# Accumulating scatters in two expert layers of a decoder

**Trace summary.** How to read it: one execution, slowest core, us unless ns; L and a number is a source line. 1 busy time by engine, 2 the same in 40 slices (tenths; PEclk the granted TensorE clock), 3 DMA queues, 4 the chain that set the end, 5 groups by cost and what they waited for, 6 DMA issues and landing times.

```text
span 1599.8 us, 27670 instructions
## 1 busy us (share of the span) xinstructions
PE 1394.5 (87%) x9268; PEld 1125.9 (70%) x9268; DVE 1104.4 (69%) x2434; ACT 934.8 (58%) x2307; POOL 824.0 (52%) x862
## 2 busy tenths in 40 slices
PE   4778999999999999857999999679898969988891
PEld 3566777777777777645999998345555549888881
DVE  4677776666666666557788964788989944665635
ACT  4666565655655655442788850467777724456653
POOL 3664554444444444433688851386868740254550
PEclk8889999999999999956999999899999987988996
DMA  4100000000000000047466567644343411244574
GB/s 147 38 27 7 28 8 8 2 8 8 2 8 2 8 1 2 1 166 283 148 235 219 212 232 252 248 133 139 122 135 122 145 28 52 93 150 166 183 252 177
DMA packets 52943, 167.85 MB, mean 105 GB/s; under 512 B 13179, under 2 KB 22341, under 8 KB 44997
## 3 DMA queue, kind: packets, MB, share of 16 engines
q1 hardware_dynamic: 45316, 145.63, 26.0%
q0 software_dynamic: 7488, 20.46, 4.0%
HBM read 149.28 MB, written 16.78 MB: 104 GB/s over the span
## 4 chain that ended last, share of the span: by engine, by line
PE 35%; DVE 9%; issue 4%; ACT 4%; POOL 3%; DMA 2%; POOLq 0%; DVEq 0%; SPq 0%; ACTq 0%
PE m_ps L1713 11%; PE m_ps L1736 10%; PE s_yps L2410 2%; DVE s_h L2337 2%; POOL s_hc L2010 2%; PE m_ps L1710 2%; PE m_ps L1731 2%; PE m_ps L1693 1%; PE m_ps L1633 1%; ACT s_dps L2081 1%; DVE s_inp L2231 1%; PE s_jps L2444 1%; PE m_ps L1643 1%; DVE tokens L1600 1%; PE s_jps L2466 1%
## 5 line engine op out<-in xcount | busy, mean ns | idle before, releaser
L306 POOL TENSOR_TENSOR a_pexp<-a_pexp,a_rsum 128x384 f32<-128x384 f32 (+1 forms) x320 | 246.5, 789 | 303.6 <-DVE a_rsum L523 303.6
L396 ACT ACTIVATE a_pexp<-a_ps,a_nmax 128x384 f32<-128x384 f32 (+1 forms) x320 | 181.2, 566 | 171.8 <-DVE a_nmax L519 171.1
L1713 PE MATMUL m_ps<-m_xT,m_w1s 128*128 128x256 f32 x1344 | 212.9, 298 | 21.1 <-issue 16.4
L1736 PE MATMUL m_ps<-m_w2s,m_hs 128*128 128x256 f32 x1344 | 205.9, 291 | 2.4 <-issue 1.4
L1713 PEld LDWEIGHTS m_ps<-m_xT,m_w1s 128*128 128x128 f32 x1344 | 187.8, 203 | 24.4 <-issue 18.6
L519 DVE TENSOR_REDUCE a_nmax<-a_ps 128x1 f32<-128x384 f32 (+1 forms) x320 | 154.1, 523 | 71.1 <-PE a_ps L620 70.1
L1736 PEld LDWEIGHTS m_ps<-m_w2s,m_hs 128*128 128x128 f32 x1344 | 184.2, 199 | 3.7 <-issue 2.9
L2010 POOL TENSOR_TENSOR s_hc<-s_h,s_bc_rows 128x1024 f32<-128x1024 f32 x64 | 151.1, 2363 | 59.3 <-DVE s_h L2337 57.8
L1096 POOL DMA_INDIRECT m_xrow<-table,m_row_from x78 | 80.8, 1036 | 143.4 <-DVE m_row_from L1431 107.2
L2337 DVE TENSOR_TENSOR_SCAN s_h<-s_dps,s_inp 128x512 f32<-128x512 f32 x128 | 149.1, 1207 | 0.0
L636 PE MATMUL a_ps<-a_ident,a_pexp 128*128 128x128 f32 x896 | 144.5, 274 | 3.4 <-ACT a_pT L255 3.0
(11 more groups left out here) (402 smaller groups left out, 3440.7 us busy)
## 6 DMA issues: line engine op xcount, KB each, us to landing
s_bc_rows<-s_bc_table SPq DMA_DIRECT2D x64, 512.0 KB, 3.7
arrived<-in_down SPq DMA_DIRECT2D x29, 1024.0 KB, 7.1
arrived<-in_up SPq DMA_DIRECT2D x23, 1024.0 KB
m_w<-in_up SPq DMA_DIRECT2D x24, 512.0 KB
m_w<-in_down SPq DMA_DIRECT2D x24, 512.0 KB
arrived<-results SPq DMA_DIRECT2D x3, 1024.0 KB, 9.1
m_fin<-results SPq DMA_DIRECT2D x4, 768.0 KB
tokens<-in_x SPq DMA_DIRECT2D x8, 256.0 KB, 6.9
```

Source lines behind the costliest of these rows:

```text
L306: nc.gpsimd.tensor_tensor(pexp[:, r, 0:n], pexp[:, r, 0:n], rsum[:, r:r + 1].to_broadcast([128, n]), ALU.mult).then_inc(normed, 1)
L396: nc.scalar.activation(pexp[:, r, 0:n], ps_s[score_bank(u)][:, 0:n], ACT.Exp, bias=nmax[:, r:r + 1], accum_out=sums[:, r:r + 1]).then_inc( ...
L1713: last = nc.tensor.matmul(ps_hid[ft % RING], w1s[wb][wp][:, k, of], xT[:, j % 2, xp, k, :], start=(k == 0 and wp == 0 and xp == 0), stop=( ...
L1736: last = nc.tensor.matmul(ps_y[j % 2][:, s, :], hs[hp][:, ft % RING, s * 128:(s + 1) * 128], w2s[wb][wp][:, ft, :], start=(ft == 0 and s = ...
```

**Timings so far.**

| what | us |
|---|---|
| median of 3 runs | 1599.33 (1598.03 to 1603.13) |
| the profiled execution's own time | 1601.58 |
| its span | 1599.8 |
| VectorE busy, GpSimd busy | 1104.4, 824.0 |
| scatters of both layers, 78 at L1113, busy | 84.1 |
| first layer's read of `results` issued | 1003.20 |
| second layer's read of `results` issued | 1570.04 |
| pairs of adds at L1600 after it, six parts | 1.42, 1.94, 1.94, 1.94, 1.94, 1.41 |
| last normalisation on ScalarE starts | 1594.54 |

**Computes.**

```python
x = _layernorm(x + _L0_attn_ref(...))
x = _layernorm(x + _L0_xattn_ref(...))
x = _layernorm(x + _L0_ffn_ref(...))      # experts, first layer
x = _layernorm(x + _L1_attn_ref(...))     # state space layer
x = _layernorm(x + _L1_xattn_ref(...))    # linear attention
x = _layernorm(x + _L1_ffn_ref(...))      # experts, second layer

# second expert layer
topv, topi = jax.lax.top_k(probs, TOP_K)
topv = topv / jnp.sum(topv, axis=-1, keepdims=True)
cw = jnp.zeros((T, E), x.dtype).at[jnp.arange(T)[:, None], topi].set(topv)
h = _gelu(jnp.einsum('td,edf->tef', xt, Wu))
y = jnp.einsum('tef,efd->ted', h, Wd)
moe = jnp.einsum('ted,te->td', y, cw)
shared = _gelu(xt @ W1) @ W2
return (shared + moe).reshape(B, S, D)
```

**Modification.** Both choices of a token now add into one row of `results`, in the DMA (`compute_op=ALU.add`). So `results` has T rows and those for empty slots, and the token's number alone gives the row. The first layer's table is filled with zeros in the attention stage, 2048 rows of 1 KB. The second layer's is first filled with `x` after the shared expert's result was added, 2 MB in four transfers that SyncE's queue issues ahead of the weights of the fourth routed tile. Each tile's scatter waits until that of the tile before it has landed, since they may hit the same token; the second layer's first one waits for the fill. The reader of the first layer adds one row per token instead of two; the reader of the second adds nothing and reads the rows straight into `x`. The GpSimd chain that computes the destinations has two instructions less, VectorE's chain ahead of it one less. In the state space layer GpSimd's adds of parts 3 and 4 are half as many, at earlier steps.

```diff
@@ -288,8 +288,9 @@
                 for table in empty:
-                    sp.dma_start(table[0:1, :], zero[:]).then_inc(s_filled, 16)
-                sp.wait_ge(s_filled, 16 * len(empty))
+                    sp.dma_start(table[0:1, :], zero[0:1, :]).then_inc(s_filled, 16)
+                sp.dma_start(sums_of.rearrange("(p t) d -> p t d", p=128), zero[:].unsqueeze(1).to_broadcast([128, ND * B, D])).then_inc(s_filled, 16)
+                sp.wait_ge(s_filled, 16 * len(empty) + 16)
 
@@ -1001,6 +999,7 @@
             by_token = table[1:T + 1, :].rearrange("(p t) d -> p t d", t=TT)
+            result_rows = results[0:T, :].rearrange("(p t) d -> p t d", t=TT)
             for g in range(GROUPS):
@@ -1016,6 +1015,11 @@
             for j in range(TILES_SHARED + 1, TILES):
+                if shared and j == TILES_SHARED + W_BUFS:
+                    for g in range(GROUPS):
+                        t = slice(g * GROUP, (g + 1) * GROUP)
+                        sp.wait_ge(y_shared, t.stop // 2)
+                        sp.dma_start(result_rows[:, t, :], x[:, t, :]).then_inc(s_based, 16)
                 load_weights(j)
@@ -1024,13 +1028,12 @@
                 sp.wait_ge(of, count)
-            result_rows = results[0:2 * T, :].rearrange("(p t n) d -> p t n d", t=TT, n=2)
             if arrivals is not None:
                 for part, done in zip(arrived_parts, arrived_sems):
-                    sp.dma_start(arrived_rows[:, part], result_rows[:, part]).then_inc(done, 16)
+                    sp.dma_start(arrived_rows[:, part, :], result_rows[:, part, :]).then_inc(done, 16)
             else:
                 for n, part in enumerate(PARTS):
-                    sp.dma_start(fin[:, part], result_rows[:, part]).then_inc(s_fin[n], 16)
+                    sp.dma_start(x[:, part, :], result_rows[:, part, :]).then_inc(s_fin[n], 16)
                 for n, part in enumerate(PARTS):
@@ -1055,10 +1058,10 @@
             nc.gpsimd.iota(number[:, 0, :], [[1, TT]], base=1, channel_multiplier=TT, allow_small_or_imprecise_dtypes=True).then_inc(s_gconst, 1)
-            nc.gpsimd.iota(number[:, 1, :], [[-1, TT]], base=-1, channel_multiplier=-TT, allow_small_or_imprecise_dtypes=True).then_inc(s_gconst, 1)
+            nc.gpsimd.iota(number[:, 1, :], [[1, TT]], base=1, channel_multiplier=TT, allow_small_or_imprecise_dtypes=True).then_inc(s_gconst, 1)
             nc.gpsimd.iota(iota_lo[:], [[1, 128]], base=0, channel_multiplier=0, allow_small_or_imprecise_dtypes=True).then_inc(s_gconst, 1)
             nc.gpsimd.iota(iota_hi[:], [[1, COLS]], base=0, channel_multiplier=0, allow_small_or_imprecise_dtypes=True).then_inc(s_gconst, 1)
-            nc.gpsimd.iota(dump[:], [[128, COLS]], base=2 * T + 2, channel_multiplier=1, allow_small_or_imprecise_dtypes=True).then_inc(s_gconst, 1)
+            nc.gpsimd.iota(dump[:], [[128, COLS]], base=T + 1, channel_multiplier=1, allow_small_or_imprecise_dtypes=True).then_inc(s_gconst, 1)
             if b_down is not None:
@@ -1097,21 +1100,23 @@
             def destinations():
-                link(nc.gpsimd.tensor_scalar(row_f[:], ids[:], 0.0, -1.0, ALU.min, ALU.max))
                 link(nc.gpsimd.tensor_scalar(pad[:], rows_f[:], 1.0, None, ALU.min))
...
                 link(nc.gpsimd.tensor_tensor(pad[:], dump[:], pad[:], ALU.subtract))
-                link(nc.gpsimd.tensor_tensor(pad[:], pad[:], row_f[:], ALU.subtract))
-                link(nc.gpsimd.tensor_scalar(row_f[:], rows_f[:], 2.0, -2.0, ALU.mult, ALU.add))
+                link(nc.gpsimd.tensor_scalar(row_f[:], rows_f[:], -1.0, None, ALU.add))
                 link(nc.gpsimd.tensor_tensor(row_f[:], row_f[:], pad[:], ALU.add))
...
                 pool.wait_ge(y_copied, q + 3)
+                if q >= 1:
+                    pool.wait_ge(landed[(j - 1) % Y_BUFS], transfers(j - 1, Y_BUFS))
+                elif shared:
+                    pool.wait_ge(s_based, 16 * GROUPS)
                 for s in range(parts_of(j)):
                     nc.gpsimd.indirect_dma_start(results, bass.IndirectOffsetOnAxis(ap=row_to[:, half_at(j) + s:half_at(j) + s + 1], axis=0),
-                                                 yrow[:, b, s, :], None).then_inc(landed[b], 16)
+                                                 yrow[:, b, s, :], None, compute_op=ALU.add).then_inc(landed[b], 16)
 
@@ -1426,8 +1431,7 @@
                 dve.wait_ge(s_numbers, 1)
-                link(nc.vector.tensor_copy(ids[:], ps_id))
-                link(nc.vector.scalar_tensor_tensor(rows_f[:], ps_id, -1.0, ids[:], ALU.mult, ALU.max))
+                link(nc.vector.tensor_copy(rows_f[:], ps_id))
                 nc.vector.tensor_copy(row_from[:], rows_f[:]).then_inc(s_from, 1)
@@ -1596,8 +1600,6 @@
                     dve.wait_ge(s_fin[n], 16)
-                    for choice in range(2):
-                        link(nc.vector.tensor_tensor(x[:, part, :], x[:, part, :], fin[:, part, choice, :], ALU.add))
                     norm_stats(part)
@@ -1949,14 +1951,10 @@
 
-            def add_arrived(n, choice, half):
+            def add_arrived(n, half):
                 cols = slice(arrived_parts[n].start + 2 * half, arrived_parts[n].start + 2 * half + 2)
-                if choice == 0:
-                    pool.wait_ge(arrived_sems[n], 16)
-                    nc.gpsimd.tensor_tensor(x[:, cols, :], x[:, cols, :], arrived_rows[:, cols, 0, :], ALU.add).then_inc(m_half, 1)
-                else:
-                    pool.wait_ge(m_half, 2 * (n - ON_POOL) + half + 1)
-                    nc.gpsimd.tensor_tensor(x[:, cols, :], x[:, cols, :], arrived_rows[:, cols, 1, :], ALU.add).then_inc(m_sum, 1)
+                pool.wait_ge(arrived_sems[n], 16)
+                nc.gpsimd.tensor_tensor(x[:, cols, :], x[:, cols, :], arrived_rows[:, cols, :], ALU.add).then_inc(m_sum, 1)
 
@@ -2252,14 +2250,12 @@
                 dve.wait_ge(arrived_sems[n], 16)
-                nc.vector.tensor_tensor(x[:, cols, :], x[:, cols, :], arrived_rows[:, cols, 0, :], ALU.add).then_inc(m_added, 1)
-                dve.wait_ge(m_added, 2 * n + 1)
-                nc.vector.tensor_tensor(x[:, cols, :], x[:, cols, :], arrived_rows[:, cols, 1, :], ALU.add).then_inc(m_added, 1)
+                nc.vector.tensor_tensor(x[:, cols, :], x[:, cols, :], arrived_rows[:, cols, :], ALU.add).then_inc(m_added, 1)
 
...
                 if n < ON_POOL:
-                    dve.wait_ge(m_added, 2 * n + 2)
+                    dve.wait_ge(m_added, n + 1)
                 else:
@@ -2544,7 +2540,7 @@
     tables = [nc.dram_tensor(f"table{n}", (T + 1, D), fp32).ap() for n in range(2)]
-    results = [nc.dram_tensor(f"results{n}", (2 * T + rows, D), fp32).ap() for n in range(2)]
+    results = [nc.dram_tensor(f"results{n}", (T + rows, D), fp32).ap() for n in range(2)]
     flat = lambda t: t.rearrange("a s d -> (a s) d")
```

More of the change, by code:

```diff
@@ L20, with attention_layers @@
 DT_MIN, DT_MAX = 0.001, 0.1
-def attention_layers(nc, sems, x_in, ctx_in, x, empty, w):
+def attention_layers(nc, sems, x_in, ctx_in, x, empty, sums_of, w):
     fp32, fp32r = mybir.dt.float32, mybir.dt.float32r
@@ L92, in attention_layers @@
         ident = sb("ident", [128, 128])
-        zero = sb("zero", [1, D])
+        zero = sb("zero", [128, D])
         minus_half = sb("minus_half", [128, ND])
@@ L833, in moe_layer @@
         wt_low = sb("wt_low", [128, 2, TT])
-        ids = sb("ids", [128, COLS])
         rows_f = sb("rows_f", [128, COLS])
@@ L862, in moe_layer @@
             arrived_rows, arrived_parts, arrived_sems = arrivals
-            weight_bufs = arrived_rows[:].rearrange("p t n d -> p (t n d)")
+            weight_bufs = arrived_rows[:].rearrange("p t d -> p (t d)")
             w1 = weight_bufs[:, 0:W_BUFS * KD * F].rearrange("p (b k f) -> p b k f", b=W_BUFS, k=KD)
@@ L877, in moe_layer @@
         yrow = sb("yrow", [128, Y_BUFS, 2, D])
-        if arrivals is None:
-            fin = sb("fin", [128, TT, 2, D])
         GCONST = 14 + (b_down is not None)
@@ L954, in moe_layer @@
         if arrivals is None:
-            s_fin = [sem(f"s_fin{n}") for n in range(len(PARTS))]; s_ended = sem("s_ended"); s_shift = sem("s_shift"); s_norm = sem("s_norm")
+            s_based = sem("s_based"); s_fin = [sem(f"s_fin{n}") for n in range(len(PARTS))]; s_ended = sem("s_ended"); s_shift = sem("s_shift"); s_norm = sem("s_norm")
             s_out = sem("s_out")
@@ L1852, in state_space_and_linear_layers @@
         ON_POOL = 3
-        SUM_AT = {3: 0, 4: 4}
+        SUM_AT = {3: 0, 4: 2}
         AHEAD_JOBS = {1: "T0", 2: "T1", 3: "R", 4: "D0", 5: "D1"}
@@ L1887, in state_space_and_linear_layers @@
         s_gc = sem("s_gc")
-        m_added = sem("m_added"); m_half = sem("m_half"); m_sum = sem("m_sum"); m_stats = sem("m_stats"); m_var = sem("m_var"); m_eps = sem("m_eps"); m_root = sem("m_root"); m_mean = sem("m_mean"); m_shift = sem("m_shift"); m_norm = sem("m_norm")
```

(15 more changed lines are left out.)

**After the run.** The kernel now needs 1.3% more time.

The kernel after takes 1618.38 us (median of 8 runs, 1612.77 to 1625.29), the kernel before 1597.99 us (8 runs, 1596.08 to 1603.13) beside it. The ratio is 1.0129, with a 95% interval of 1.0106 to 1.0152. The two profiled spans are 1618.9 and 1599.8 us, 19.1 us apart.

A forecast was written before the change was run, and what follows sets the result against it. The prediction took VectorE to bound the kernel at the end, where each part waits for its two adds. It summed 1599.3 - 10.5 - 2 + 4.5 + 0.5 = 1591.8 us and predicted 1592 us, range 1583 to 1603.

The forecast's parts named there:

- The six pairs of adds at the end vanish: End of the program: VectorE's two adds per part, 10.6 us over six parts, vanish and the read halves; 10.5 us gained.
- One add less per part at the hand-over: First expert layer to state space layer: one of two adds per part remains, GpSimd has four fewer later; 2 us gained.
- Fill and base write: Zero fill and 2 MB base write lie in stretches where transfers have slack; 0.5 us charged.
- The one-part tiles slip: Second layer's last seven tiles: at 4.2 us issue plus landing they slip, with gathers behind on GpSimd; 4.5 us charged.
- Tiles of two parts are far apart and hide it.: Two-part tiles: far enough apart to hide each scatter's wait for the tile before to land; nothing charged.
- The prediction's way to the slower side: Second layer's last seven tiles: adding scatters take 6 us issue to landing under weight loads; about 1606 us, slower 0.12.

**Why the prediction was wrong.**

The prediction was 1592 us with a range of 1583 to 1603; the kernel takes 1618.4 us, 20.4 us more than before (1598.0).

**The main cause.** The scatter that adds is the loss: with plain writes in its place and all the rest of the change kept, the kernel took 1582.4 us, 36.0 us less than with it. It works in two ways. In the first expert layer 15 periods of two-part tiles took 187.7 us instead of 171.0, and with the adding writes put alone into the kernel before, without any new wait, 190.2 us. In the second layer it works together with the new wait for the landing of the tile before. Its two-part and one-part stretches took 129.9 and 36.5 us, where adding writes without the wait took 103.4 and 26.3 (before: 120.5 and 25.7). In the sum of these two stretches of the second layer, 146.2 us before, the add alone gives 129.7 us, the wait alone 151.1, all of the change with plain writes 153.1, and the kernel after 166.4: only both together lose that much.

**Step by step.**

- *The six pairs of adds at the end vanish, 10.5 us.* From the read to the end it was 29.8 us and is 20.0: 9.8 us gained. Right, 0.7 us short of the forecast.
- *One add less per part at the hand-over, 2 us.* From the read to the second expert layer 4.6 us were gained. Right in kind, too small in size. Kernels with the old readers had 310.7 to 314.0 us there, those with the new ones 304.9 to 307.3.
- *Fill and base write, 0.5 us.* No loss shows: the first scatter of the first layer stands at 778.4 us (before 778.9), and the second layer's first scatter comes 102.7 us after its first load (before 107.5). But this second stretch was 101.2 to 101.7 us in the four runs that have no base write, and 97.8 us in both other runs that have one. So the 4.8 us of this one pair of profiles can't be credited to the change, and no run shows a cost of the base write.
- *The one-part tiles slip, 4.5 us in sum; tiles take 4.2 us from issue to landing.* Issue and wait are 1.54 and about 3.0 us, so 4.5 us, close to the guess. The second layer lost 10.8 us there and 1.4 us at the last landing, more than twice the sum. Some 5 us of it fell on the last five tiles, as charged, and 5.8 us on the first two (6.4 and 7.7 us apart instead of 5.4 and 2.9), where GpSimd waited up to 4.8 us for a landing. In the first layer one-part tiles were 6.7 to 8.3 us apart before, and the stretch did not grow (50.0 us, before 50.8), although GpSimd waited for six landings there. The size was off.
- *"Tiles of two parts are far apart and hide it."* This is the step that failed; the sum had nothing for these tiles. It looked only at the time until a scatter has landed, and gave no price to the issue on GpSimd, which went from 0.98 to 1.57 us, twice a tile, nor to what stands beside and behind that issue. These stretches lost 16.7 and 9.4 us, more than the other losses together (10.8, 1.4 and 1.4). The wait itself was hidden in the first layer (once, 5.6 us), but not in the second, where tiles come 8.7 us apart on average (six times, 24.8 us). The prediction's way to the slower side, one-part tiles at a pace of 6 us, fits the first two of them alone and was not the main way either.

**How the first layer loses.** Shown: the adding writes alone do it, with no wait for landing. TensorE's new gaps wait for VectorE's split of the hidden rows, and VectorE has hardly any room left: its weight subtraction (the low part of split weights, of which GpSimd makes some chunks and VectorE the others) went from 987 to 1535 ns on average, and its busy time in the 15 periods from 147.6 to 176.9 us (182.2 with the adding writes alone), while TensorE needs 171 us. With two of GpSimd's own four subtractions in a tile cut to half their width, adding writes kept, that subtraction took 724 ns, VectorE was busy for 137.9 us, the stretch took 173.5 us and the kernel 1603.9. That excludes the doubled packets as cause. A fill of 0.55 or 0.76 us behind each scatter in the kernel before made GpSimd just as full (150.7 and 153.0 us, with the adding writes alone 152.5), but left VectorE at 158.0 and 160.0 us, and the stretch took 171.1 us both times. So the stretch grew by over 10 us only where VectorE's busy time passed the 171 us of TensorE, and GpSimd's own busy time does not tell it. Not shown is why VectorE's subtraction is held behind GpSimd's so much more often beside adding scatters (32 and 36 of 53 over 1 us) than with the fill (11 and 12). Who starts first does not explain it: with the fill, VectorE's subtraction started 0.05 us ahead of GpSimd's pair and took 0.68 us at one place, and started 0.13 us ahead and took 3.24 us at the next.

**What stays open in the second layer.** The kernel before is itself in a poor rhythm there: TensorE stands still for up to 2.9 us at a time. Between 1421 and 1558 us its longest total of waits reads

```profile
PE m_ps L1713 <- issue: 16.4, 7, 2.9
```

and in the two-part stretch the granted clock was 0.92 of full speed (2.4 GHz; the rest is time at the lower level, 1.2 GHz):

```profile
1421.30:1541.80 120.50, 102.56 (x762) 99.24 (x761) 73.84 (x148) 78.25 (x189) 66.58 (x63) 0.92 0.56 189
```

Both edits that lengthened GpSimd's part without a wait broke that rhythm: the fill gave 100.4 us, the adding writes alone 103.4 us, both at 1.00. Why is not settled. If the adding writes are put in first and the wait second, the 9.4 us are the net of a gain of about 17 us and a loss of about 26 us by the wait, and neither could be read from the rows of before. With plain writes the wait changed this stretch little: 118.6 us with the wait alone, 123.2 with all of the change but the add.

No run takes the wait out of the kernel after, since two adding writes could then meet in one row. In the Trainium skill, "DMA: Bandwidth & Descriptors", section "Rules for kernel authors", an accumulating transfer reads its row and writes it later, and another write that lands in between is lost. No run here shows that.

**What to carry to other kernels.**

Price a DMA that adds on three clocks: its issue on GpSimd, its landing, and the order that it forces between transfers; the bytes that it saves the reader say nothing of these. An engine that is not on the chain of waits can still run out of room within a tile: before saying that a longer instruction is hidden, add up what each engine does in one tile, with the time for which its instructions are held behind another engine's. Here VectorE, which got no new work, went from 147.6 to 176.9 us beside TensorE's 171. And where a pipeline alternates between a long and a short tile, as the second layer does, a small change can move it far: a fill of half a microsecond behind each scatter made it 20 us shorter. So compare stretch by stretch and not by the total: with the adding writes alone the kernel was only 0.3% slower, the net of 19 us lost in one layer and 17 us gained in the other.

**What the runs showed of the hardware.**

- An indirect scatter of 128 rows of 1 KB occupied GpSimd for 0.96 us at the least and 0.98 us in the median when it writes, and for 1.54 and 1.57 us when it adds. The mean over both layers was 1.08 and 1.65 us.
- From the start of the last scatter's issue to that of the read behind it, 2.5 us with a plain write and 3.8 to 3.9 us with an adding one, in all traces.
- The adding scatter has two packets for each one of the plain scatter: 14976 instead of 7488 for the same 20.46 MB.
- A VectorE subtraction with both inputs in SBUF (128x512) took 0.68 us alone and 3.15 us behind two like ones on GpSimd, which took 3.09 us; the longest took 4.28 us. It could also start 0.13 us ahead of such a pair and take 3.24 us. A GpSimd fill of the same size did not hold it: a subtraction begun at 803.84, inside a fill from 803.50 to 804.05, took 0.68 us.
- In the second layer of the kernel after, TensorE stood still for 4.59 us until 1559.31, and the granted clock was the lower level from 1558.0 to 1564.8 us. Four 128x128 matmuls took 1.06 us in that time and 0.61 us behind it. How much of the loss of the one-part stretch this is, if any, is not shown: GpSimd stood waiting for landings there.
